# Graph convolution with residual layer norm: who normalizes the last two graphs, and who issues the last store

**Trace summary.** The page is one execution under the profiler, slowest core; times in us unless marked ns, Lnnn a source line. Parts: engine busy times, 40 slices in busy tenths (PEclk is TensorE's granted clock), DMA queues, the critical chain, the costliest instruction groups (busy, mean ns, idle before and its releaser), DMA issues.

```text
span 419.0 us, 6953 instructions
## 1 busy us (share of the span) xinstructions
PE 408.6 (98%) x2533; PEld 366.8 (88%) x2533; DVE 308.9 (74%) x653; ACT 173.7 (41%) x292; POOL 102.6 (24%) x76
## 2 busy tenths in 40 slices
PE   7999999999999999999999999999999999999993
PEld 4889989898898989989898898989989898998993
DVE  3646877959788695877969687795977869685556
ACT  3526263262624516263352625426163451625230
POOL 3041222323023232212323122232302323221022
PEclk8999999999999999999999999999999999999997
DMA  7794054170713518063270804518062361101002
GB/s 225 221 168 65 1 136 66 51 150 25 152 23 115 85 50 150 3 148 50 73 127 25 169 7 122 79 50 150 25 140 37 104 100 45 55 2 50 2 2 101
DMA packets 135805, 35.06 MB, mean 84 GB/s; under 512 B 117104, under 2 KB 134768, under 8 KB 135792
## 3 DMA queue, kind: packets, MB, share of 16 engines
q1 hardware_dynamic: 135648, 34.74, 37.0%
q10 hardware_dynamic: 144, 0.13, 0.1%
HBM read 26.48 MB, written 8.39 MB: 83 GB/s over the span
## 4 chain that ended last, share of the span: by engine, by line
PE 95%; DVE 2%; DMA 1%; issue 0%; ACT 0%; SPq 0%; POOL 0%; DVEq 0%
PE acc_b L290 11%; PE acc_b L292 10%; PE acc_b L291 10%; PE acc_c L290 10%; PE acc_c L292 10%; PE acc_c L291 10%; PE acc_a L328 5%; PE acc_a L329 5%; PE acc_a L292 5%; PE acc_a L290 5%; PE acc_a L332 5%; PE acc_a L291 5%; DMA x_rows<-in_x 1%; DVE y L652 1%; DVE stats L638 0%
## 5 line engine op out<-in xcount | busy, mean ns | idle before, releaser
L240 POOL TENSOR_TENSOR x_lo<-x_rows,x_hi 128x1024 fp32r<-128x1024 f32 x15 | 36.1, 2407 | 159.7 <-DVE x_hi L598 149.0
L290 PE MATMUL acc_c<-s_hi,adjT_hi 128*128 128x256 f32 x248 | 69.5, 280 | 0.3 <-DVE s_lo L571 0.3
L291 PE MATMUL acc_c<-s_lo,adjT_hi 128*128 128x256 f32 x248 | 69.2, 279 | 0.0
L292 PE MATMUL acc_c<-s_hi,adjT_lo 128*128 128x256 f32 x248 | 69.2, 279 | 0.0
L476 ACT ACTIVATE axT_hi<-acc_a 128x512 fp32r<-128x512 f32 x32 | 19.2, 599 | 105.9 <-PE acc_a L292 104.7
L255 POOL TENSOR_TENSOR rstd<-var_eps,minus_half 128x2 f32<-128x2 f32 (+1 forms) x34 | 24.8, 730 | 146.8 <-DVE var_eps L626 142.4
L469 ACT ACTIVATE adjT_hi<-turned 128x512 fp32r<-128x512 f32 x62 | 36.6, 599 | 56.3 <-DVE turned L554 51.6
L652 DVE TENSOR_SCALAR y<-y,mean,rstd 128x256 f32<-128x256 f32 x60 | 51.1, 893 | 4.7 <-POOL rstd L255 4.7
L290 PE MATMUL acc_b<-adjT_hi,s_hi 128*128 128x512 f32 x128 | 49.8, 389 | 0.0
L292 PE MATMUL acc_b<-adjT_hi,s_lo 128*128 128x512 f32 x128 | 49.8, 389 | 0.0
L291 PE MATMUL acc_b<-adjT_lo,s_hi 128*128 128x512 f32 x128 | 49.8, 389 | 0.0
(11 more groups left out here) (83 smaller groups left out, 967.3 us busy)
## 6 DMA issues: line engine op xcount, KB each, us to landing
adj_raw<-in_adj SPq DMA_DIRECT2D x60, 256.0 KB, 4.5
out_y<-y SPq DMA_DIRECT2D x31, 256.0 KB, 2.2
x_rows<-in_x SPq DMA_DIRECT2D x15, 512.0 KB, 3.5
adj_raw<-in_adj SPq DMA_DIRECT2D x1, 1024.0 KB, 7.6
w_raw<-in_W SPq DMA_DIRECT2D x3, 256.0 KB, 5.2
x_rows<-in_x SPq DMA_DIRECT2D x4, 128.0 KB, 4.0
b_rows<-in_b SPq DMA_DIRECT2D x1, 512.0 KB, 12.8
out_y<-y SPq DMA_DIRECT2D x1, 128.0 KB, 2.3
```

What stands on the lines that cost most here:

```text
L240: nc.gpsimd.tensor_tensor(x_lo[:], x_rows[s][:], x_hi[:].bitcast(F32), ALU.subtract).then_inc(x_lo_ready, 1)
L290: nc.tensor.matmul(acc, st_hi, mv_hi, start=start, stop=False)
L291: nc.tensor.matmul(acc, st_hi, mv_lo, start=False, stop=False)
L292: return nc.tensor.matmul(acc, st_lo, mv_hi, start=False, stop=stop)
```

**Starting point.**

| what | value |
|---|---|
| time, median of 3 runs (lowest to highest) | 420.98 us (420.75 to 421.23) |
| the profiled execution's own time | 420.77 us |
| its span in the trace | 419.0 us |
| granted TensorE clock, mean share of full speed | 0.991 |
| busy: TensorE / VectorE / ScalarE / GpSimd | 408.6 / 308.9 / 173.7 / 102.6 us |
| chain of waits that ended last: TensorE / VectorE / DMA | 95% / 2% / 1% |
| stores of 256 KB, SyncE: issue to landing, median | 2.2 us |
| store of 128 KB, SyncE: issue to landing | 2.3 us |
| store of 128 KB, ScalarE: issue to landing | 2.5 us |

**Computes.**

```python
def _gcn_layer(x, adj, W, b):
    support = jnp.einsum('bnf,fh->bnh', x, W)
    return jnp.einsum('bnm,bmh->bnh', adj, support) + b
h = relu(_gcn_layer(x, adj, W1, b1))
h = relu(_gcn_layer(h, adj, W2, b2))
x = _layernorm(x + _gcn_layer(h, adj, W3, b3), axis=-1)   # (x - mean) / sqrt(var + 1e-5)
```

**Change tried.** ScalarE scales graph B-2 in place, each tile in two activations: one adds minus the mean as a bias, the other multiplies by the root. VectorE writes minus the mean for that graph (a factor of -0.5 in place of 0.5). One tile of the last graph, tile 2, is scaled by ScalarE in the same way, with a minus mean that GpSimd makes between the roots of tiles 2 and 3; ScalarE issues this tile's store. VectorE scales tiles 0, 1 and 3 of the last graph. GpSimd adds the bias to the last x directly behind that of B-2, ahead of B-2's roots. The last graph has a variance and a root buffer of its own. SyncE issues the last tile's store.

```diff
@@ sync
-            for b in range(LOOPED, B - 1):
+            for b in range(LOOPED, B - 2):
                 step(0, b, b + SLOTS < B)
-            store(0, B - 1, [(1, range(2), None), LAST_PARTS[2]])
+            def store_scaled(b, count, tiles):
+                mine = slice(tiles.start, tiles.stop)
+                sp.wait_ge(y_scaled, count)
+                sp.dma_start(out_dram[b, :, mine], y[b % SLOTS][:, mine]).then_inc(stored[b % SLOTS], DMA)
+            store_scaled(B - 2, 1, range(2))
+            store_scaled(B - 2, 2, range(2, 4))
+            def store_last(tiles):
+                mine = slice(tiles.start, tiles.stop)
+                sp.dma_start(out_dram[B - 1, :, mine], y[(B - 1) % SLOTS][:, mine]
+                             ).then_inc(stored[(B - 1) % SLOTS], DMA)
+            sp.wait_ge(y_normed, 2 * (B - 2) + 2)
+            store_last(range(2))
+            sp.wait_ge(y_normed, 2 * (B - 2) + 3)
+            store_last(range(3, 4))
+            sp.wait_ge(stored[(B - 2) % SLOTS], 2 * dma_count(0, B - 2))
             sp.wait_ge(stored[(B - 1) % SLOTS], 2 * dma_count(0, B - 1 - SLOTS) + 3 * DMA)
@@ gpsimd
-            def root(r, u, parts):
+            def root(r, u, parts, var_eps=var_eps, rstd=rstd):
...
-            for b in range(LOOPED, B - 1):
+            for b in range(LOOPED, B - 2):
                 step(0, b, b + 2 < B)
+            bias_x(0, B - 2)
             bias_x(0, B - 1)
-            root(0, B - 1, LAST_PARTS)
+            root(0, B - 2, HALF_PARTS)
+            root(0, B - 1, LAST_PARTS[:-1], last_var, last_rstd)
+            for _, tiles, _ in LAST_PARTS[2:-1]:
+                mine = slice(tiles.start, tiles.stop)
+                nc.gpsimd.tensor_scalar(minus_mean[:, mine], mean_var[:, mine, 0], -1.0, None, ALU.mult
+                                        ).then_inc(minus_ready, 1)
+            root(0, B - 1, LAST_PARTS[-1:], last_var, last_rstd)
@@ scalar, behind the last step
-            i, tiles, _ = LAST_PARTS[-1]
-            mine = slice(tiles.start, tiles.stop)
-            act.wait_ge(y_normed, 2 * (B - 1) + i + 1)
-            act.dma_start(out_dram[B - 1, :, mine], y[(B - 1) % SLOTS][:, mine]
-                          ).then_inc(stored[(B - 1) % SLOTS], DMA)
+            def centre_and_scale(b, n, shift, root, count):
+                y_n = y[b % SLOTS][:, n]
+                nc.scalar.activation(y_n, y_n, ACT.Identity, bias=shift[:, n:n + 1]).then_inc(y_centred, 1)
+                act.wait_ge(y_centred, count)
+                return nc.scalar.activation(y_n, y_n, ACT.Copy, scale=root[:, n:n + 1])
+            for i, tiles, _ in HALF_PARTS:
+                act.wait_ge(rstd_ready, 2 * (B - 2) + i + 1)
+                for n in tiles:
+                    last = centre_and_scale(B - 2, n, mean, rstd, n + 1)
+                last.then_inc(y_scaled, 1)
+            for i, tiles, _ in LAST_PARTS[2:-1]:
+                act.wait_ge(minus_ready, 1)
+                centre_and_scale(B - 1, tiles[0], minus_mean, last_rstd, MT + 1).then_inc(y_scaled, 1)
+                mine = slice(tiles.start, tiles.stop)
+                act.wait_ge(y_scaled, 3)
+                act.dma_start(out_dram[B - 1, :, mine], y[(B - 1) % SLOTS][:, mine]
+                              ).then_inc(stored[(B - 1) % SLOTS], DMA)
@@ vector
-            def add(r, u, parts):
+            def add(r, u, parts, half=0.5):
...
-                    nc.vector.tensor_scalar(mean[:, mine], mean_sum[:, mine], 0.5, None, ALU.mult
+                    nc.vector.tensor_scalar(mean[:, mine], mean_sum[:, mine], half, None, ALU.mult
...
-                    nc.vector.tensor_scalar(var_eps[:, n:n + 1], mean_var[:, n, 1:2], EPS, None, ALU.add
+                    nc.vector.tensor_scalar(last_var[:, n:n + 1], mean_var[:, n, 1:2], EPS, None, ALU.add
...
-            def scale(r, u, parts, mean):
+            def scale(r, u, parts, mean, rstd=rstd):
...
-            add(0, B - 2, HALF_PARTS[:1])
+            add(0, B - 2, HALF_PARTS[:1], -0.5)
             h2(B - 1)
-            add(0, B - 2, HALF_PARTS[1:])
+            add(0, B - 2, HALF_PARTS[1:], -0.5)
             s3(B - 1)
-            scale(0, B - 2, HALF_PARTS, mean)
             dve.wait_ge(x_biased, B)
-            last_mean = mean_var[:, :, 0]
             add_last(LAST_PARTS)
-            scale(0, B - 1, LAST_PARTS, last_mean)
+            scale(0, B - 1, LAST_PARTS[:2] + LAST_PARTS[3:], mean_var[:, :, 0], last_rstd)
```

More of the change, by code:

```diff
@@ L113, in gcn_resnorm @@
         rstd = sb("rstd", [P, MT])
+        minus_mean = sb("minus_mean", [P, MT])
+        last_var = sb("last_var", [P, MT])
+        last_rstd = sb("last_rstd", [P, MT])
         turned = [bank(f"turned{k}") for k in range(2)]
@@ L158, in gcn_resnorm @@
         rstd_ready, y_normed = sem("rstd_ready"), sem("y_normed")
+        minus_ready = sem("minus_ready")
+        y_centred, y_scaled = sem("y_centred"), sem("y_scaled")
         def graph(r, u):
```

**After the run.** New time over old: 0.9975, so close to no change.

The changed kernel took 419.97 us (median of 14 runs) against 420.99 us for the kernel before (14 runs), 1.02 us less; the ratio is 0.9975, with a 95% interval from 0.9967 to 0.9984. The span of the profiled execution is 417.7 us.

A forecast was written before the change was run, and what follows sets the result against it. TensorE was taken to bound the loop and VectorE the end after its last matmul. A 1.11 us earlier first addition, plus slightly sooner store landing, gave 1.1 to 1.2 us less: 419.8 us, range 419.4 to 420.4.

The forecast's parts named there:

- The size and the limit of the gain: Last graph's first addition on VectorE: released by TensorE at about 408.76 us, 1.11 us earlier, not the 2.49 us of scaling removed.
- The sum: Whole kernel: 1.1 to 1.2 us less, from 420.98 to 419.8 us.
- The pace of the last tiles: Last graph's four tiles on VectorE: still 1.20 us each, longer than TensorE's, so statistics, last root and last scaling shift 1.11 us.
- the scaling's 2.49 us: VectorE's scaling of the graph ahead of the last, from 407.45 us: 2.49 us to be taken off VectorE.
- The tail: Last graph's end: three VectorE scalings instead of four hardly add, the fourth having waited for the root ending at 415.49 us.
- SyncE's stores: Last stores: SyncE's land in 2.2 to 2.3 us against ScalarE's 2.5; its store just ahead may cost 0.2 us.
- The steps: ScalarE's scaling of the graph ahead: eight steps of about 0.42 us from 406.81, ending near 410.3 us.
- The feared table loads: ScalarE's alternating functions reload its table ten times at 1.28 us, giving about 429 us; slower overall had chance 0.05.

**Why the prediction held, and where its reasons were off.**

The main cause of the gain: at the end of the kernel VectorE scaled the graph ahead of the last while GpSimd added the bias to the last x, and the two collided. Four scalings took 2.49 us beside the bias and 1.37 us without it (with the bias alone moved earlier), and the last graph's first addition, for which TensorE's tile was ready, came about 1.04 us late: it started 1.43 us after the start of the tile's last matmul, and 0.39 us after it with the change. All that follows on VectorE and GpSimd moved by that much, and the time fell by 1.02 us (420.99 to 419.97). The collision in the kernel before (timeline of GpSimd, then the four scalings with their shortest, median and longest time in ns):

```profile
406.42 2.40 POOL L247 TENSOR_TENSOR x_rows<-x_rows,b_rows 128x1024 f32<-128x1024 f32 x1
...
L652 DVE TENSOR_SCALAR y<-y,mean,rstd x4: 400/402/1521, 407.5 to 409.5; 128x256 f32<-128x256 f32 x4
```

- **The size and the limit of the gain.** The prediction said that not the 2.49 us of scaling are won but 1.11 us, since VectorE then waits for TensorE. That held: VectorE idles 1.29 us and is released by TensorE. The addition starts 0.39 us after the start of the tile's last matmul, not 0.32, so the shift is 1.04 us. The sum, 1.1 to 1.2 us less and 419.8 us, was 0.1 to 0.2 us too large; 419.97 us lies inside the range of 419.4 to 420.4.
- **The pace of the last tiles.** Forecast at 1.20 us each, measured 1.20: VectorE's additions and statistics follow one another without a wait, and the shift passed to the end undiminished. The last issue of a store starts 6.58 us after the matmul instead of 7.64, 1.06 us earlier.
- **What brings the gain.** Here the prediction's reasoning was incomplete. It named the scaling's 2.49 us as the thing to remove, saw the bias beside it, and did not ask how long the scaling would be without it. 1.12 us of the 2.49 (2.49 - 1.37) were the collision. With the bias moved alone, and the scaling left on VectorE, the kernel took 0.9969 of the time before (0.9954 to 0.9984); with the scaling moved alone and the bias left late, 0.9970 (0.9959 to 0.9981). The whole change gives 0.9975 (0.9967 to 0.9984). So the parts do not add: each takes away the same wait, and the first addition then starts 0.38 to 0.42 us after the matmul, about as early as TensorE's tile allows. That either part alone is enough rests on sizes that happen to lie close together: the undisturbed scaling and the late bias both end about 0.1 us after TensorE's tile.
- **The tail.** The prediction said that three scalings instead of four hardly matter, because the fourth had waited for GpSimd's last root anyway. The conclusion held: with only one tile of the last graph scaled by ScalarE and the last store issued by SyncE, and all else as before, the ratio was 0.9998 (0.9986 to 1.0010). The reason did not hold, and the conclusion came out by luck: in the kernel before, the fourth scaling followed the third without a wait and started 0.15 us after the root's end. With one scaling less the last one does wait for the root and starts 0.10 us after its end, so that little is won only because the root ended just ahead. The prediction also let SyncE's stores land a little sooner than ScalarE's, worth up to 0.1 us in its sum. In the changed kernel two engines issue stores within 0.04 us of each other (414.17 and 414.21), and SyncE's last one took 2.4 us to land, ScalarE's 2.7; ScalarE's last store before took 2.5. From the start of the last issue to the end of the span it is 2.9 us in both kernels, so nothing was won here. This and the addition's start, 0.07 us later than forecast, account for the overestimate.
- **ScalarE.** The steps were put at 0.42 us, from 0.60 us for twice the elements; they lasted 0.49 to 0.51 us, so the estimate was too low; the two differ in more than the elements, since the 0.60 us were read from PSUM (TensorE's output memory) and the steps read from SBUF (the on-chip working memory). It cost nothing: ScalarE had 2.79 us to spare before its own tile. The feared table loads did not come; Identity, Copy and Relu ran without one in between.
- **What the prediction did not look for.** The early bias meets another scaling, some 30 us ahead of the end, and holds it: two scalings there took 4.79 us instead of 2.74. VectorE's next low parts then end 1.02 us before TensorE's product that reads them begins, instead of 3.06 us. TensorE did not wait, but the prediction did not ask how much margin there was.

Why a bias holds a scaling is told by the Trainium skill, "SBUF — State Buffer", section "Who interferes with whom": GpSimd shares a pair of ports with VectorE, `tensor_scalar` may use it, and whichever instruction comes first keeps it to its end. The traces agree: with the bias running from 406.42 to 408.82 the first of the four scalings lasted 1.52 us, until 408.97, and the other three 0.40 us each. The same section says that a VectorE instruction with at most one SBUF input, outside those modes, does not contend. The traces agree here too: the low part of the last support, which reads one operand from PSUM, took 0.69 us with the bias beside it and 0.69 us without.

**What to carry to other kernels.**

Before moving work off an engine, ask how long it would be without its neighbour: a long mean for an operation that also occurs at 0.4 us points to a collision, and moving the neighbour may be a change of three lines. Bound a gain by what ends the next wait (here TensorE's tile, 1.04 us away, not the 2.49 us removed), and do not add up parts that shorten the same wait. When an operation is moved to "idle" time of its engine, look at what the other engines do there and how much margin they have.

**What the runs showed of the hardware that was not expected.**

- Two GpSimd additions in a row (4.79 us together) held two VectorE scalings for about one addition each: the longest single scaling in that stretch lasted 2.48 us, against 0.40 us undisturbed. No scaling got ahead of the second addition, and none was held for both.
- An activation from SBUF to SBUF over 128x256 elements took 0.49 to 0.51 us, one over 128x512 elements from PSUM 0.60 us.
- Two stores of 256 and 128 KB from SyncE and one of 128 KB from ScalarE, issued within 1 us: 2.4 and 2.7 us to landing for the two small ones when ScalarE's was issued together with SyncE's first; with ScalarE's issued last (the kernel with the early bias alone) 2.1 and 2.3 us. The kernel before, with ScalarE's issued last too, had 2.3 and 2.5 us, so that the order makes the difference is not shown.
